# A two-layer RWKV and mixture-of-experts kernel: every norm moved to tokens on the partitions, with a new order on all engines

### What is the reference?

```
for layer in (0, 1):
    mod = (silu(c) @ wmod).reshape(batches, 6, 1, 128)
    sa, ca, ga, sb, cb, gb = [mod[:, n] for n in range(6)]
    h = layernorm(x) * (1 + ca) + sa
    x = x + ga * mix(h)
    h = layernorm(x) * (1 + cb) + sb
    x = x + gb * experts(h)

layernorm(x):  (x - mean(x)) / sqrt(var(x) + 1e-5)
mix, layer 1:  y = recurrence(r, k, v, decay)
               y = (y - mean_of_head(y)) / sqrt(var_of_head(y) + eps) * ln_g + ln_b
               return y * g @ Wo.T
experts(h):    p = softmax(h @ Wr + br); the 2 best of 8, weights summing to 1
               sum over the two e of  weight_e * (act(h @ W1[e] + b1[e]) @ W2[e] + b2[e])
```

### What was edited?

All layer norms and group norms now have the tokens on the partitions while they are taken. PE multiplies each tile of a block by the centring matrix from the other side (the tile as weights, L805; L1045 by heads), so that a tile arrives in PSUM with its tokens on the partitions. For the layer norm ACT squares each 128x128 tile and writes the sum along the free dimension (`accum_out`), four instructions for a block (L593); for the group norm it squares the block and DVE sums by heads (L1405). DVE takes the root as before and multiplies the centred block by it, broadcast along the features (L1162, L1413). PE turns the four tiles back by transposes (L813, L1052), and ACT applies scale and shift in one Identity out of PSUM (L600, L742); for the group norm DVE then gates (L1419). The two columns of constants for sums are gone, and DVE's constants are set later. The diff leaves out the same changes of the group norm on ACT and PE, and the rest of the orders. All five order strings are new; PE has 217 idle transposes in place of 259, all in the head, in 14 places, where before 116 stood in one place ahead of the first output projection.

```diff
     "PE":
-        "a2 m a2 b2 a2 b2 a2 b5 a w116 a6 w18 a2 w9 a w2 a m a w9 a w65 b5 w2 b w14 b2 w9 b w2 b w9 b t w4 b t f2 t s f2 "
...
+        "a2 b2 m a2 u7 a3 b4 m b w8 a2 w10 a2 w28 a2 w7 a w11 a w9 a w9 a w74 b4 w30 b2 w4 b w2 b w9 b w9 t b f2 t s2 f4 "
...
-                    act.activation(blk(sq[b], i), ln_bank(l, b, i), ACT.Square).then_inc(s_sq[b], 1)
-                    yield
-                    act.activation(blk(xc[b], i), ln_bank(l, b, i), ACT.Copy).then_inc(s_xc[b], 1)
+                    for n in range(TPB):
+                        part = slice(n * P, (n + 1) * P)
+                        ins = act.activation(blk(sq[b], i)[:, part], ln_bank(l, b, i)[:, part], ACT.Square,
+                                             accum_out=ln_rs[:, b, 0, i, n:n + 1])
+                    ins.then_inc(s_sq[b], 1)
+                for i in blocks_:
+                    yield
+                    act.wait_ge(s_mod, 2 * (l // 2) + 2)
+                    act.wait_ge(s_back[b], nth(l, i))
+                    act.activation(h_blk(b, i), ln_bank(l, b, i), ACT.Identity, bias=mod[:, l // 2, 3 * (l % 2), b:b + 1],
+                                   scale=one_c[:, l // 2, l % 2, b:b + 1]).then_inc(s_h[b], 1)
...
-                    pe.matmul(ln_bank(l, b, i), cent[:], x_blk(b, i), start=True, stop=True).then_inc(s_cx[b], 1)
+                    for n in range(TPB):
+                        last = pe.matmul(ln_bank(l, b, i)[:, n * P:(n + 1) * P], x_blk(b, i)[:, n * P:(n + 1) * P], cent[:],
+                                         start=True, stop=True)
+                    last.then_inc(s_cx[b], 1)
                 for i in blocks_:
-
-                    yield
-                    pe.wait_ge(s_set, 1)
-                    pe.wait_ge(s_sq[b], nth(l, i))
-                    pe.wait_ge(s_xc[b], nth(l, i))
+                    yield
+                    pe.wait_ge(s_ident, 16)
+                    pe.wait_ge(s_nrm[b], nth(l, i))
                     for n in range(TPB):
-                        last = pe.matmul(ln_bank(l, b, i)[:, n:n + 1], blk(sq[b], i)[:, n * P:(n + 1) * P],
-                                         jcol[:], start=True, stop=True)
-                    last.then_inc(s_var[b], 1)
-                for i in blocks_:
-
-                    yield
-                    pe.wait_ge(s_rsd[b], nth(l, i))
-                    for n in range(TPB):
-                        last = pe.matmul(ln_bank(l, b, i)[:, n * P:(n + 1) * P], ln_rs[:, b, 1, i, n:n + 1].broadcast_to([P, P]),
-                                         ident[:], start=True, stop=True)
-                    last.then_inc(s_rs[b], 1)
+                        last = pe.transpose(ln_bank(l, b, i)[:, n * P:(n + 1) * P], blk(xc[b], i)[:, n * P:(n + 1) * P], ident[:])
+                    last.then_inc(s_back[b], 1)
...
             def layer_norm(l, b, blocks_):
-                half, L = l % 2, l // 2
-                yield
-                for i in blocks_:
-                    dve.wait_ge(s_var[b], nth(l, i))
-                    link(dve.tensor_scalar(ln_rs[:, b, 0, i, :], ln_bank(l, b, i)[:, 0:TPB], LN_EPS, None, ALU.add))
                 lo, hi = blocks_[0], blocks_[-1] + 1
                 v, y, w = [ln_rs[:, b, n, lo:hi, :].rearrange("p k t -> p (k t)") for n in range(3)]
-                inverse_root(v, y, w, [(ln_rs[:, b, 1, i, :], ln_rs[:, b, 2, i, :], s_rsd[b]) for i in blocks_])
+                yield
                 for i in blocks_:
-                    yield
-                    dve.wait_ge(s_mod, 2 * L + 2)
-                    dve.wait_ge(s_xc[b], nth(l, i))
-                    dve.wait_ge(s_rs[b], nth(l, i))
-                    link(dve.scalar_tensor_tensor(blk(xc[b], i), blk(xc[b], i), one_c[:, L, half, b:b + 1],
-                                                  ln_bank(l, b, i), ALU.mult, ALU.mult))
-                    dve.tensor_scalar(h_blk(b, i), blk(xc[b], i), mod[:, L, 3 * half, b:b + 1], None, ALU.add).then_inc(s_h[b], 1)
+                    dve.wait_ge(s_sq[b], nth(l, i))
+                link(dve.tensor_scalar(v, v, 1.0 / P, LN_EPS, ALU.mult, ALU.add))
+                inverse_root(v, y, w)
+                for i in blocks_:
+                    yield
+                    dve.tensor_tensor(blk(xc[b], i).rearrange("p (t n) -> p t n", n=P),
+                                      ln_bank(l, b, i).rearrange("p (t n) -> p t n", n=P),
+                                      ln_rs[:, b, 1, i, :].unsqueeze(2).broadcast_to([P, TPB, P]), ALU.mult).then_inc(s_nrm[b], 1)
...
-                    dve.wait_ge(s_gv[b], i + 1)
-                    link(dve.tensor_scalar(gn_rs[:, b, 0, i].rearrange("p t h -> p (t h)"), side(i)[:, 0:BLK // HK],
-                                           GN_EPS, None, ALU.add))
+                    dve.wait_ge(s_gs[b], i + 1)
+                    link(dve.tensor_reduce(gn_rs[:, b, 0, i].rearrange("p t h -> p (t h)"),
+                                           blk(A["y"], i).rearrange("p (g k) -> p g k", k=HK), AX_X, ALU.add))
                 lo, hi = blocks_[0], blocks_[-1] + 1
                 v, y, w = [gn_rs[:, b, n, lo:hi].rearrange("p k t h -> p (k t h)") for n in range(3)]
-                inverse_root(v, y, w, [])
+                link(dve.tensor_scalar(v, v, 1.0 / HK, GN_EPS, ALU.mult, ALU.add))
+                inverse_root(v, y, w)
                 for i in blocks_:
-                    wi, yi = [gn_rs[:, b, n, i].rearrange("p t h -> p (t h)").unsqueeze(2).broadcast_to([P, BLK // HK, HK]) for n in (2, 1)]
-                    dve.scalar_tensor_tensor(blk(A["K"], i).rearrange("p (g k) -> p g k", k=HK), wi, 1.5, yi, ALU.add,
-                                             ALU.mult).then_inc(s_ge[b], 1)
+                    yi = gn_rs[:, b, 1, i].rearrange("p t h -> p (t h)").unsqueeze(2).broadcast_to([P, BLK // HK, HK])
+                    dve.tensor_tensor(blk(A["K"], i).rearrange("p (g k) -> p g k", k=HK),
+                                      side(i).rearrange("p (g k) -> p g k", k=HK), yi, ALU.mult).then_inc(s_ge[b], 1)
                 for i in blocks_:
                     yield
                     dve.wait_ge(s_gc[b], i + 1)
-                    dve.wait_ge(s_gr[b], i + 1)
                     dve.wait_ge(*read_count(b, job("g"), i))
-                    link(dve.scalar_tensor_tensor(blk(A["y0"], i), blk(A["y0"], i), col(C_LNG), side(i), ALU.mult, ALU.mult))
-                    dve.scalar_tensor_tensor(blk(A["y0"], i), blk(A["y0"], i), col(C_LNB), blk(A["G"], i), ALU.add,
-                                             ALU.mult).then_inc(s_yn[b], 1)
+                    dve.tensor_tensor(blk(A["y0"], i), blk(A["y0"], i), blk(A["G"], i), ALU.mult).then_inc(s_yn[b], 1)
```

64 lines of the change are left out of this document (28 added, 36 removed), and 20 rows, old and new, of the table ORDER.

### What does the profiler show before the change?

The page is one execution under the profiler, slowest core; times in us unless marked ns, Lnnn a source line. Parts: engine busy times, 40 slices in busy tenths (PEclk is TensorE's granted clock), DMA queues, the critical chain, the costliest instruction groups (busy, mean ns, idle before and its releaser), DMA issues.

```text
span 500.8 us, 8445 instructions
## 1 busy us (share of the span) xinstructions
PE 441.0 (88%) x2792; PEld 348.9 (70%) x2792; DVE 275.8 (55%) x610; ACT 215.6 (43%) x501; POOL 171.0 (34%) x186
## 2 busy tenths in 40 slices
PE   5987987989999599998999698886999999999991
PEld 3647686779999486556876464332697788999980
DVE  1789779460000125447989887948989863300012
ACT  4279122146667324567543031352243244554550
POOL 4000004707777102003253000273133166576560
PEclk9899779889999959999999888897999999999996
DMA  7991003155775603373794200175757455667733
GB/s 271 420 364 52 0 1 111 50 161 155 222 247 179 207 40 87 106 258 112 216 286 138 85 1 0 42 242 162 234 178 216 137 159 150 206 190 203 225 103 127
DMA packets 41355, 79.41 MB, mean 159 GB/s; under 512 B 7198, under 2 KB 20884, under 8 KB 40928
## 3 DMA queue, kind: packets, MB, share of 16 engines
q1 hardware_dynamic: 36096, 70.32, 44.8%
q0 software_dynamic: 5216, 8.55, 5.0%
HBM read 61.52 MB, written 19.60 MB: 162 GB/s over the span
## 4 chain that ended last, share of the span: by engine, by line
PE 46%; DVE 34%; issue 8%; DMA 5%; ACT 3%; POOL 2%; SPq 0%; DVEq 0%; POOLq 0%; ACTq 0%
PE PP L949 12%; PE PP L929 12%; PE PP L1012 7%; DVE arena L1402 7%; DVE arena L1407 4%; DVE arena L1395 4%; PE PP L796 2%; DMA arena<-y_rows 2%; POOL xg_rows L558 2%; PE PP L1032 2%; PE PP L910 2%; DMA y_rows<-ys,xg 1%; DVE arena L1178 1%; PE PP L812 1%; PE PP L946 1%
## 5 line engine op out<-in xcount | busy, mean ns | idle before, releaser
L567 POOL DMA_INDIRECT y_rows<-ys,xg x99 | 100.2, 1012 | 164.3 <-ACT ys L690 144.6
L558 POOL DMA_INDIRECT xg_rows<-htok,row_of x64 | 65.3, 1020 | 152.6 <-DVE htok L1315 133.2
L1336 DVE TENSOR_TENSOR arena<-arena 128x512 f32<-128x512 f32 x8 | 5.5, 690 | 114.0 <-DMA arena<-y_rows 114.0
L949 PE MATMUL PP<-w_ring,hid 128*128 128x128 f32 x472 | 64.3, 280 | 1.2 <-ACT hid L678 1.2
L929 PE MATMUL PP<-xs,w_ring 128*128 128x128 f32 x472 | 63.0, 279 | 0.9 <-ACT hid L678 0.9
L929 PEld LDWEIGHTS PP<-xs,w_ring 128*128 128x128 f32 x472 | 58.6, 194 | 6.4 <-issue 6.1
L949 PEld LDWEIGHTS PP<-w_ring,hid 128*128 128x128 f32 x472 | 58.9, 194 | 3.4 <-ACT hid L678 1.8
L690 ACT ACTIVATE ys<-PP,xg 128x128 f32<-128x128 f32 x99 | 35.3, 374 | 41.3 <-PE PP L949 40.2
L682 ACT ACTIVATE hid<-PP 128x512 f32<-128x512 f32 x53 | 31.6, 597 | 48.7 <-PE PP L949 24.9
L929 PE MATMUL PP<-xs,w_own 128*128 128x128 f32 x320 | 42.9, 280 | 0.4 <-ACT hid L678 0.4
L949 PE MATMUL PP<-w_own,hid 128*128 128x128 f32 x320 | 42.7, 277 | 0.3 <-ACT hid L678 0.3
(11 more groups left out here) (187 smaller groups left out, 660.3 us busy)
## 6 DMA issues: line engine op xcount, KB each, us to landing
w_ring<-experts_dram SPq DMA_DIRECT2D x59, 512.0 KB, 4.7
w_own<-experts_dram SPq DMA_DIRECT2D x8, 1024.0 KB, 9.0
arena<-v_rows SPq DMA_DIRECT2D x32, 256.0 KB, 5.0
xg<-xg_rows SPq DMA_DIRECT2D x35, 132.0 KB
xg_rows<-w_ring SPq DMA_DIRECT2D x3, 1518.0 KB, 9.9
arena<-y_rows SPq DMA_DIRECT2D x8, 512.0 KB, 4.8
...
```

The source lines that it names most:

```text
L558: pool.indirect_dma_start(xg_rows[g], bass.IndirectOffsetOnAxis(row_of[:, g, k, t:t + 1], 0), htok[:, k, t, :], None, bounds_check=NQ[g] * ...
L567: pool.indirect_dma_start(y_rows[g], bass.IndirectOffsetOnAxis(xg[:].bitcast(I32)[:, m % XG, o, C_IDX:C_IDX + 1], 0), ys[:, n % YR, :], No ...
L949: last = pe.matmul(second_bank(n), hid[:, n % HID, c * P:(c + 1) * P], weights_of(n)[:, FH + c * P:FH + (c + 1) * P], start=(F == 1 and c ...
```

### What were the times without the change?

| | |
|---|---|
| median of 3 runs | 496.73 us (496.48 to 498.54) |
| the profiled execution | 502.57 us, span 500.8 us, mean granted PE clock 0.933 |
| instructions in it | 8445 |
| PE busy | 441.0 us (88%) |
| DVE busy | 275.8 us (55%) |
| ACT busy | 215.6 us (43%) |
| POOL busy | 171.0 us (34%) |

### Did it help?

Faster: a run takes 3.2% less time than it did.

The changed kernel takes 482.91 us (median of 4 runs, 480.84 to 484.15), the kernel before beside it 497.63 us. The ratio is 0.9675, 95% interval 0.9586 to 0.9764. The forecast was 486.0, with a range of 476 to 497. This ratio takes all four executions of the kernel before, 496.48 to 503.92; in the ratios of the experiments, executions more than 1.5% above the fastest of the same kernel are left out.

A forecast was written before the change was run, and what follows sets the result against it. The tail was taken as PE's own work, with a chain of dependent steps ahead of it. Terms −6.5 − 3.2 − 4.5 + 15 − 11.3 = −10.5, 2.1% of 502.57; 496.73 × 0.979 = 486 us, range 476 to 497.

The forecast's parts named there:

- A: Head, start to first expert block: −6.5 us, from the new ScalarE order and a shorter norm of batch 0.
- B: Group 0's expert sums to batch 0's projections, with the norm between: −3.2 us.
- C: End of batch 0's scan to X, nearly all DVE work in norms: −4.5 us.
- D: The hole, X to the third group's first expert block: +15 us, its routing standing behind more mixing pairs on DVE.
- X: Start of batch 1's projections, at 300.49 us before the change and forecast near 286.
- The rival by which the hole would be shorter: Mixing pairs after X take 1.44 us; D is +10, A reaches −8, total −17.0, 479.9 us; chance 0.22.
- slower: Rival: PE holds the third group's first block behind eight head sums and a centring; D at +32 gives 503; chance 0.08.
- E: The tail, third group's first expert block to last expert matmul: −11.3 us, 13.0 of PE busy time × 0.87.
- The Squares with a sum: ScalarE's Squares in the norms: taken at 1.52 us per block of four, bounds 0.6 and twice 1.52.
- The idle transposes: Rival: idle transposes in the head fail to keep PE's clock up; A turns to +2, 494.7 us; chance 0.03.
- the stages put at 0: First expert block to group 0's last update of x, batch 0's projections to scan end, and after the last expert matmul: 0.

The follow-up runs named there:

- experiment 4: The changed kernel with the old order of the head on ScalarE and DVE alone; 491.81 us, ratio 0.9832 against the kernel before.
- the first execution: The first profiled execution of the unchanged kernel before, from which the prediction's sum was made; 502.57 us.
- Experiments 5 and 10: 5: the changed kernel without its 217 idle transposes, 485.59 us; 10: the changed kernel with 71 more ahead of the third group's first block, 484.16 us.
- experiment 1: The kernel before, with no edit, profiled a second time (the second execution); 493.1 us.

### Why was the prediction right?

The mechanism held in kind in each term: the norms' chains and the tail pay, and the hole ahead of the third group takes much of that back. The sizes did less well, and the total is in part luck (below). Point by point:

- *A.* The order of the head was the larger part, about 6.5 us by experiment 4. I let the weighted scan start at 28.1; it started at 25.48. Of the 8.0 us by which it moved, 3.2 lie behind the running maximum of batch 0 (10.85 us from there before, 7.69 after), which is the step through ACT as costed. The other 4.8 lie ahead of it, where I had 2.3 for the shorter norm. Batch 0's root starts 2.7 us earlier, of which 1.5 are the late start of the first execution (its centring begins at 6.20 us, after the change at 4.70); from that root to the maximum it takes 8.1 us instead of 10.2, although batch 1's root stands in between in both kernels, and after the change its two products as well. The timeline of DVE, before, and then after (the roots of batch 0 and batch 1, and the maximum):

```profile
12.43 0.16 DVE L1169 TENSOR_SCALAR ln_rs<-PP 128x4 f32<-128x4 f32 x1 [5.55 <-PE PP L804]
...
20.10 0.35 DVE L1169 TENSOR_SCALAR ln_rs<-PP 128x4 f32<-128x4 f32 x2
...
22.60 2.29 DVE L1192 TENSOR_TENSOR_SCAN arena<-a0c,PP 128x1024 f32<-128x1024 f32 x1
```

```profile
9.72 0.17 DVE L1158 TENSOR_SCALAR ln_rs<-ln_rs 128x8 f32<-128x8 f32 x1 [5.16 <-ACT arena L593]
...
14.21 0.17 DVE L1158 TENSOR_SCALAR ln_rs<-ln_rs 128x8 f32<-128x8 f32 x1
...
17.79 2.29 DVE L1176 TENSOR_TENSOR_SCAN arena<-a0c,PP 128x1024 f32<-128x1024 f32 x1
```

  A slip of the sum: its own terms put the end of the second norm's products at 49.2 + 6.9 = 56.1 and not at 57.2, so the routing at 62.3. They ended 7.0 us after the update of x, and the routing started at 61.82.
- *B.* The term was sized wrongly at both ends. I put 2.3 us of half blocks on the path; they lie in the shadow of Squares and root, and next to nothing was added (PE turns back 0.15 us after the first product ends). The rest, 8.7, became 7.81, the first block being centred at 164.43, before the second update of x ends. And the 14.24 from which I started held a clock of 0.61, so the stage moved by 6.4 against one execution and by 3.7 against the other.
- *C.* Undersized by 0.9. The stage took 18.08 us where I had 17.4 for DVE's operations and 1.6 for waits; DVE's waits in it are 1.2 (0.6 each for ACT's Square and Identity), which leaves 16.9 for its operations. The 128x512 reduction, put at 0.69 from another shape, took 0.69.
- *D.* Right in place and gates (X + 35 against X + 36), 2.3 us short in the first block: I had the eight scan steps end near X + 62 and the slots arrive then, and added 0 to 2. PE was at half the clock there, the eighth sum ended at X + 64.5, and a centring of 2.04 us and a second set of transposes stood behind it. Against the second execution of before, the term is +19.0. The rival by which the hole would be shorter (pairs at DVE's own 1.44 us) was half right: six pairs ran at 1.39 from 285.81 on, but then DVE waited 4.35 us for the projections on PE, and the routing began 24.6 us behind X, about 2 earlier than I had it. In the rival "slower", the others' terms add up to 25.5, not 25.8.
- *E.* -12.0 against -11.3, made of the terms that I had named. That the next instruction overlaps (0.87) was a little too careful.
- *The Squares with a sum.* The price lay below my choice, 1.0 us for a block, between the bounds. By the Trainium skill, "ScalarE: Activation LUTs", section "What ACT_TABLE_LOAD costs", my estimate was 0.8; the trace is nearer to that than to 1.52, and has a read of the accumulator as a record of its own.
- *The idle transposes.* The Trainium skill, "TensorE: Matmul & The Clock Gate", section "Part 4: PE-mode transpose", has the clock's upper level not engage for transposes. Experiments 5 and 10 speak against it here: with them the granted clock was 0.85 and 1.00, without them 0.54 and 0.50, in the same stretches.

What I did not see is how much of the profiled execution was its own. I scaled a sum made against a 502.57 us execution to the median, which assumes that the slowness is spread evenly; experiment 1 shows it in a few places, a norm that the change shortens, a late load ahead of the first one and the hole of D among them. Against the execution that the sum was made from, the change is -19.3 and the sum of -10.5 little more than half of it: A is short by 2.8, B by 3.2, C by 0.9, E by 0.7, the stages put at 0 by 3.4, and D by 2.3 the other way. That -10.5 lies near the -9.8 against the second execution is luck: there D is short by 4.0, and what the other terms lack, 3.3 in all, makes up for most of it. The median moved by 14.7, between the two.
